# The second FFN's signed column turn: from a TensorE permutation to transfers on chip

## The chip, the cores and the metric

The kernel runs on one core of a Trainium2 chip. The metric is the device time of one execution in microseconds (us), as the median of several runs; lower is better. The times of the kernel before are 634.88, 636.44 and 637.73 us, median 636.44.

Names of engines: PE is TensorE, PEld its weight loads, DVE is VectorE, ACT is ScalarE, POOL is GpSimd, SP is SyncE. SP computes nothing here: it waits and issues DMAs.

## The reference, cut to what matters

The input is x of 16 batches x 128 tokens x 128 features, and a context of the same shape. Four layers follow one another; each adds an attention-like part and then an FFN to x. The change lies in layer 1's FFN, called the second FFN (the first is layer 0's). On the normalized x it computes:

```
o_r, o_i, p_r, p_i = split(out, 4, axis=-1)           # 32 features each
twist(out) = concat([p_r, -p_i, -o_r, o_i])
gf = global_net(mean over tokens of x)                # 1 number per batch
repeat 3 times:
    tf = sigmoid(w4 . gelu(w3 . gelu(w2 . gelu(w1 . out))))   # widths 128, 64, 32, 1
    coupling = 0.1 + adaptive_range * (0.7*gf + 0.3*tf - 0.5) * 2
    out = out + coupling * twist(out)
```

So `twist` is a fixed permutation of the four groups of 32 features with a sign for each, and the coupling is one number for each token. The attention that follows (layer 2's) reads keys and values of the context, which don't depend on x.

## The kernel before, in words

Features lie on the 128 partitions here, tokens along the free axis. `xall` (seen as `xcols`) holds the normalized x as 4 chunks (NC = 4) of 512 columns (CW = 512: 4 batches x 128 tokens). The FFN's loop runs CYCLES = 3 times over the 4 chunks; two chunks make a pair, so there are 6 rounds of a pair each. All engines run their own queues in order and meet by semaphores.

For one round PE does, by line: L1520 the product with w1, once for each of the two chunks (into prob_ps); L1528 the product with w3 for the pair before (into score_ps); L1536 the product with w4 for the pair before, two products with 32 rows each; L1539 the product of the chunk with the constant matrix `C["twist"]`, once for each chunk of the pair before, which moves the groups and puts the signs (into chain_ps); L1544 the product with w2. Their order on PE's queue in round n is L1520 (first chunk), L1528, L1520 (second chunk), L1536 x2, L1539 x2, L1544 x2. Each f32 product of 512 columns shows as two instructions in the trace.

ACT takes each of these out of PSUM: L1564 a Gelu for each chunk, L1571 and L1581 the Gelus behind L1528 and L1544, L1578 a Tanh for each chunk (the sigmoid by its tanh form). Its order in a round is L1564, L1571, L1564, L1578 x2, L1581.

DVE then updates a chunk in three steps: L1492 makes the coupling from the tanh (`tf * sc + acoef`), L1496 multiplies it with the turned chunk in PSUM (`tws = bank[6 + u] * tf`), L1497 adds it to `xcols`. `s_cyc` counts these updates. PE's L1520 for a chunk waits for the update of that chunk in the cycle before. `bit_b1_parts` (L1612 to L1615), four steps on a bias row of the last FFN, runs on DVE once, ahead of the second cycle. After the loop PE transposes the chunks back (L1552), and DVE adds them to `x_sb` (L1100).

SP's queue around this place: for each chunk c, `next_keys_sp(sp, 0, c)` loads the keys of the next attention (6 DMAs of 128 KB, L628, and for c = 2 and 3 one load of values of 432 KB, L633), then `late_sp(sp, 2, c)` stores the keys and values of the attention after that (L503 twice, L613). Then `late_stored` and `queries_sp` follow, which wait for the stores and for the next attention's queries. Slot 2 of the query slots, a part of `wmoe`, is free until those queries are loaded.

Of the kernel before, what the change touches and what calls it, by code (L numbers as in the profile page):

```python
# [7 lines left out]
ALU = mybir.AluOpType  # L8
# [7 lines left out]
P = 128  # L16
# [3 lines left out]
NC = B // CB  # L20
CW = CB * P
# [21 lines left out]
def past(n):  # L43

    return n + 1 + LEAD
# [36 lines left out]
def make_constants():  # L82

    c = {}
    eye = np.eye(P, dtype=np.float32)
    p = np.arange(P)
    c["ident"] = eye

    half, d, place = p // 64, (p % 64) // 8, p % 8
    head = 2 * place + half  # L90
    perm = np.zeros((P, P), np.float32)
    perm[head * HD + d, p] = 1.0
    c["perm"] = perm
    selr = np.zeros((P, 2, P), np.float32)
    for h in range(2):
        for pair in range(2):
            for part in range(2):
                selr[64 * h + 2 * pair + part, pair, :] = 1.0
    c["selr"] = selr.reshape(P, 2 * P)

    angle = 2 * np.pi * (np.outer(p, p) % P) / P
    c["dft"] = np.concatenate([np.cos(angle), np.sin(angle)], 1).astype(np.float32)
    own = (p[:, None, None] % 32 // HD == np.arange(CB)[None, :, None]) & (p[:, None, None] % HD == p[None, None, :] % HD)
    c["sel8"] = own.astype(np.float32).reshape(P, CB * P)

    tw = np.zeros((P, P), np.float32)
    for to, fr, s in ((0, 2, 1), (1, 3, -1), (2, 0, -1), (3, 1, 1)):
        for k in range(32):
            tw[32 * fr + k, 32 * to + k] = s
    c["twist"] = tw  # L110
    c["before"] = (p[:, None] < p[None, :]).astype(np.float32)
    row = p % 32
    c["b1_terms"] = np.stack([-(row % 3 != 0).astype(np.float32) * (row < 5), -(row == 2).astype(np.float32)], 1)
    c["first"] = np.broadcast_to(NE - np.arange(NE, dtype=np.float32), (P, NE))
    c["tile_rows"] = np.broadcast_to(P * np.arange(B, dtype=np.float32), (P, B))
    c["token"] = (P * np.arange(B)[None, :] + p[:, None]).astype(np.float32)
    c["no_token"] = (P * (B + np.arange(NX))[None, :] + p[:, None]).astype(np.float32)
    c["tile_no"] = np.broadcast_to(np.arange(NX, dtype=np.float32), (P, NX))
    return c
# [33 lines left out]
def build_program(nc, I, out):  # L153
    with ExitStack() as ctx:
# [105 lines left out]
        def spare_slot(i):  # L260
            return spare[:, i * B * P:(i + 1) * B * P]

        def as_slot(t):
            return t.bitcast(BF16).rearrange("p (h b t) -> p h b t", h=8, b=CB)
        k_slot = [k_own[:, 0], k_own[:, 1], as_slot(spare_slot(0)), as_slot(spare_slot(1))]
        q_slot = [as_slot(xall[:].rearrange("p b t -> p (b t)")), as_slot(tbuf[:].rearrange("p a n -> p (a n)")),
                  as_slot(spare_slot(2)), as_slot(spare_slot(3))]
        ctxT = spare_slot(4).rearrange("p (c n) -> p c n", c=NC)
        v_out = spare[:, 5 * B * P:5 * B * P + 4 * CB * (H // 2) * VW].rearrange("p (u a w) -> p u a w", u=4, w=VW)
        w_g = sb("w_g", [P, NE])  # L270
# [57 lines left out]
        def item(name, per=1):  # L328
            s = sem(name)
            s_lead.append((s, per))  # L330
            return s
# [41 lines left out]
            sem("s_bit_rs"), sem("s_bit_x_b2"), sem("s_bit_rec_parts"), sem("s_bit_rec_transposed"), sem("s_bit_rec_rows"))  # L373
        s_bqs = sem("s_bit_norm_steps")
        s_w1 = sem("s_w1")
        s_c1, s_g1, s_c2, s_g2, s_c3, s_g3, s_c4, s_g4, s_cyc, s_twp, s_tws = (
            item(f"s_tw_{k}") for k in ("p1", "g1", "p2", "g2", "p3", "g3", "p4", "g4", "cyc", "twp", "tws"))
        s_dve = sem("s_dve")

        block = ctx.enter_context(nc.Block())  # L380
# [1087 lines left out]
        def twist_dve(dve, ch):  # L1468
            st = ST_TWIST

            ar = b_l1[:, 7:8]
            for c in range(NC):
                dve.wait_ge(s_xT, past(tjob(st, c)))
                dve.tensor_reduce(gx[:, 0, c * CB:(c + 1) * CB], xall[:, c * CB:(c + 1) * CB, :], AX.X, ALU.add)
            ch.step(dve.drain())
            dve.tensor_scalar(gx[:, 0, :], gx[:, 0, :], 1.0 / P, None, ALU.mult).then_inc(s_dve1, 1)


            dve.wait_ge(s_act1, ACT1["g3"])
            ch.step(dve.tensor_scalar(acoef[:], gx[:, 3, :], ar, 0.7, ALU.mult, ALU.mult))  # L1480
            ch.step(dve.tensor_scalar(acoef[:], acoef[:], 0.1, None, ALU.add))
            ch.step(dve.tensor_scalar(sc[:, 13:14], ar, 0.3, None, ALU.mult))
            dve.drain().then_inc(s_dve1, 1)
            for y in range(CYCLES):
                if y == 1:
                    bit_b1_parts(dve, ch)
                for c in range(NC):
                    n, u = NC * y + c, c % 2
                    cols = xcols[:, c * CW:(c + 1) * CW]
                    t3 = tf[:, u, :].rearrange("p (b t) -> p b t", b=CB)  # L1490
                    dve.wait_ge(s_g4, past(n))
                    ch.step(dve.scalar_tensor_tensor(out=t3, in0=t3, scalar=sc[:, 13:14],  # L1492
                                                     in1=acoef[:, c * CB:(c + 1) * CB].unsqueeze(2).broadcast_to([P, CB, P]),
                                                     op0=ALU.mult, op1=ALU.add))
                    dve.wait_ge(s_twp, past(n))
                    ch.step(dve.tensor_tensor(tws[:, u, :], bank[6 + u][:], tf[:, u, :], ALU.mult))  # L1496
                    dve.tensor_tensor(cols, cols, tws[:, u, :], ALU.add).then_inc(s_cyc, 1)  # L1497

        def twist_update(dve, ch, c):
            dve_update_chunk(dve, ch, ST_TWIST, c, RP_CORR + 2 * NC + c)  # L1500

        def twist_pe(pe):
            st = ST_TWIST
            for k in range(3):
                pe.wait_ge(s_dve1, DVE1["gmean"]) if k == 0 else pe.wait_ge(s_act1, ACT1[f"g{k}"])
                w = GC[k + 1]
                pe.matmul(bank[5][0:w.shape[1], 0:B], w, gx[0:w.shape[0], k, :], start=True, stop=True).then_inc(s_pe1, 1)
            pe.wait_ge(s_act1, ACT1["g3"])


            pairs = NC // 2 * CYCLES

            def cols(n, k):
                c = 2 * (n % 2) + k
                return xcols[:, c * CW:(c + 1) * CW]

            def first(n, k):
                pe.wait_ge(s_cyc, past(2 * (n - 2) + k))
                pe.wait_ge(s_g1, past(2 * (n - 1) + k))
                pe.matmul(bank[2 + k][:], CN[1], cols(n, k), start=True, stop=True).then_inc(s_c1, 1)  # L1520
            for n in range(pairs + 1):
                m = n - 1
                if n < pairs:
                    first(n, 0)
                if n > 0:
                    pe.wait_ge(s_g2, past(m))
                    pe.wait_ge(s_g3, past(m - 1))
                    pe.matmul(bank[0][0:64, :], CN[3], h2[:], start=True, stop=True).then_inc(s_c3, 1)  # L1528
                if n < pairs:
                    first(n, 1)  # L1530
                if n > 0:
                    pe.wait_ge(s_g3, past(m))
                    pe.wait_ge(s_g4, past(2 * (m - 1) + 1))
                    for k in range(2):
                        r = slice(32 * k, 32 * k + 32)
                        pe.matmul(bank[4 + k][:], CN[4][r, :], h3[r, :], start=True, stop=True).then_inc(s_c4, 1)  # L1536
                    for k in range(2):
                        pe.wait_ge(s_cyc, past(2 * (m - 1) + k))
                        pe.matmul(bank[6 + k][:], C["twist"], cols(m, k), start=True, stop=True).then_inc(s_twp, 1)  # L1539
                if n < pairs:  # L1540
                    pe.wait_ge(s_g1, past(2 * n + 1))
                    pe.wait_ge(s_g2, past(n - 1))
                    for k in range(2):
                        pe.matmul(bank[1][64 * k:64 * k + 64, :], CN[2], h1[:, k, :], start=True, stop=True).then_inc(s_c2, 1)  # L1544
            for c in range(NC):
                u = c % 2
                pe.wait_ge(s_cyc, past(NC * (CYCLES - 1) + c))
                pe.wait_ge(s_g4, past(NC * CYCLES - 1))
                pe.wait_ge(s_xup, bank_used(st, c))
                for k in range(CB):  # L1550
                    b = c * CB + k
                    mm = pe.transpose(bank[2 + u][:, k * P:(k + 1) * P], xall[:, b, :], ident)  # L1552
                mm.then_inc(s_rp, 1)
# [676 lines left out]
        def _(sp):  # L2230
# [29 lines left out]
                late_sp(sp, 1, c)  # L2260
            late_stored(sp, 1)
            for c in range(NC):
                next_keys_sp(sp, 0, c)
                late_sp(sp, 2, c)
            late_stored(sp, 2)
            queries_sp(sp, 1)
            for c in range(2):
# [196 lines left out]
```

## Time and profile before

| | us |
|---|---|
| median of three runs | 636.44 |
| the profiled execution | 636.72 |
| its span (first to last instruction) | 634.9 |
| PE busy / DVE busy / ACT busy | 529.2 / 408.1 / 336.8 |
| the loop, first L1520 to last L1497 (about) | 211.6 to 264.5 |

The profile is one execution. What lies around the span is 636.72 - 634.9 = 1.8 us. "Busy" is the time in which an engine had an instruction in flight. The granted clock is a share of 2.4 GHz: 1.00 is 2.4 GHz, 0.50 is 1.2 GHz; a value between them means that the stretch holds both. The chain of waits is followed back from the last instruction, at each step to what released it, or to the instruction before it on its engine.

### The profile page before, as it was taken

The page shows a single profiled execution, that of the slowest core. Times are in us where ns is not written, and L with a number is a line of the kernel's source. Part 1 is how long each engine was busy: PE and PEld are TensorE (multiplying, and loading weights), DVE is VectorE, ACT ScalarE, POOL GpSimd, SP SyncE. Part 2 cuts the span into 40 slices and gives each one's busy share as a digit, 9 for nine tenths or more (in the row PEclk, how much of TensorE's full clock was granted, in tenths as well). Part 3 has the DMA queues.
Part 4 walks back from the last instruction along what each step waited for, and adds up shares of the span by engine and source line. Part 5 has one row for each costly group of instructions (what it writes and reads, how often), then busy time and mean ns, then how long its engine had stood idle before and what let it go on. Part 6 is the DMA issues. An engine that isn't in the chain of part 4 may idle for free.

```text
span 634.9 us, 14724 instructions
## 1 busy us (share of the span) xinstructions
PE 529.2 (83%) x5433; PEld 349.8 (55%) x5446; DVE 408.1 (64%) x1103; ACT 336.8 (53%) x575; POOL 181.8 (29%) x264
## 2 busy tenths in 40 slices
PE   3774979989789799575999998989995559999786
PEld 3762645657657222223666555579995226655354
DVE  5755759873947265866889545334442748899487
ACT  3663747763443455144777631235552237767896
POOL 3355312341202000130025223603332220444461
PEclk9996879996975699876999899999999578999879
DMA  6299951000539800038624293144112788110001
GB/s 186 59 254 281 206 133 31 3 3 1 159 82 225 212 1 0 1 67 141 121 76 89 48 338 102 50 87 85 52 47 61 155 136 138 33 30 2 2 18 51
DMA packets 46213, 59.74 MB, mean 94 GB/s; under 512 B 9056, under 2 KB 37088, under 8 KB 43840
## 3 DMA queue, kind: packets, MB, share of 16 engines
q1 hardware_dynamic: 42016, 48.03, 32.2%
q0 software_dynamic: 3168, 10.38, 7.2%
q8 instruction: 45, 0.74, 0.5%
q10 hardware_dynamic: 960, 0.40, 0.2%
q14 instruction: 24, 0.20, 0.1%
HBM read 38.91 MB, written 19.88 MB: 93 GB/s over the span
## 4 chain that ended last, share of the span: by engine, by line
PE 58%; DVE 21%; ACT 9%; issue 7%; DMA 3%; SPq 1%; another core or an unknown queue 0%; POOLq 0%; ACTq 0%; POOL 0%; DVEq 0%
PE chain_ps L697 7%; DVE negm L723 5%; PE score_ps L659 4%; PE prob_ps L679 4%; PE prob_ps L471 3%; PE chain_ps L1801 3%; PE score_ps L1794 3%; PE prob_ps L1794 3%; PE prob_ps L684 3%; PE chain_ps L718 3%; PE prob_ps L1520 2%; PE prob_ps L1770 2%; PE prob_ps L1744 2%; PE prob_ps L669 2%; PE chain_ps L713 2%
## 5 line engine op out<-in xcount | busy, mean ns | idle before, releaser
L723 DVE TENSOR_REDUCE negm<-score_ps 128x8 f32<-128x1024 f32 x96 | 117.4, 1223 | 30.1 <-PE score_ps L659 28.8
L811 ACT ACTIVATE probs<-prob_ps 128x1024 f32<-128x1024 f32 x96 | 95.1, 1023 | 7.8 <-PE prob_ps L684 6.6
L1032 POOL TENSOR_TENSOR rstd<-vareps,neg_half 128x4 f32<-128x4 f32 x24 | 24.9, 1037 | 212.9 <-DVE vareps L780 212.9
L697 PE MATMUL chain_ps<-probs,v_in 128*18 128x128 f32 x1536 | 64.4, 287 | 1.3 <-ACT probs L811 1.3
L805 ACT ACTIVATE maxrows<-prob_ps 128x512 bf16<-128x512 bf16 x48 | 28.7, 597 | 38.2 <-PE prob_ps L669 38.1
L697 PEld LDWEIGHTS chain_ps<-probs,v_in 128*18 128x18 f32 x1536 | 35.2, 100 | 16.5 <-issue 7.8
L679 PE MATMUL prob_ps<-maxrows,selb 48*128 48x512 bf16 x192 | 39.3, 406 | 0.0
L1954 POOL DMA_INDIRECT y_dram<-yo,xr x23 | 21.9, 952 | 55.2 <-DVE yo L1888 55.2
L1881 DVE TENSOR_TENSOR tws<-tws,prob_ps 128x512 f32<-128x512 f32 x23 | 15.8, 688 | 27.3 <-PE prob_ps L1794 27.3
L799 ACT ACTIVATE attT<-chain_ps 128x128 f32<-128x128 f32 x48 | 13.3, 277 | 36.0 <-PE chain_ps L713 36.0
L1072 PE MATMUL score_ps<-cst,xn 128*128 128x128 f32 x64 | 13.5, 355 | 18.5 <-DVE xn L1064 16.1
L764 DVE TENSOR_TENSOR x_sb<-x_sb,chain_ps 128x128 f32<-128x128 f32 x48 | 13.8, 288 | 20.3 <-PE chain_ps L718 18.7
L1077 ACT ACTIVATE xT<-score_ps 128x512 f32<-128x512 f32 x12 | 7.2, 596 | 36.0 <-PE score_ps L1072 36.0
L1064 DVE TENSOR_SCALAR xn<-x_sb,mv,rstd 128x128 f32<-128x128 f32 x80 | 24.6, 407 | 0.9 <-PE score_ps L1072 0.8
L1801 PE MATMUL chain_ps<-wmoe,tws 128*128 x184 | 24.5, 276 | 0.6 <-DVE yo L1888 0.6
L659 PE MATMUL score_ps<-k_own,xall 48*128 48x128 bf16 x192 | 12.6, 269 | 14.4 <-DVE negm L723 11.9
L1492 DVE SCALAR_TENSOR_TENSOR tbuf<-tbuf,sc,acoef 128x512 f32<-128x512 f32 x12 | 9.0, 748 | 24.1 <-ACT tbuf L1578 24.1
L1794 PE MATMUL score_ps<-xs,ymask 128*128 128x128 f32 x184 | 24.4, 275 | 0.1
L1794 PE MATMUL prob_ps<-xs,ctx_in 128*128 128x128 f32 x184 | 24.3, 275 | 0.0
L1801 PEld LDWEIGHTS chain_ps<-wmoe,tws 128*128 128x128 f32 x184 | 22.4, 192 | 0.9 <-issue 0.8
L1794 PEld LDWEIGHTS score_ps<-xs,ymask 128*128 128x128 f32 x184 | 22.4, 192 | 0.3 <-issue 0.3
L1794 PEld LDWEIGHTS prob_ps<-xs,ctx_in 128*128 128x128 f32 x184 | 22.4, 192 | 0.0
(360 smaller groups left out, 1294.2 us busy)
## 6 DMA issues: line engine op xcount, KB each, us to landing
qk_parts<-parts SPq DMA_DIRECT2D x48, 192.0 KB, 5.2
wmoe<-qk_parts SPq DMA_DIRECT2D x48, 128.0 KB, 5.6
wmoe<-in_L_ffn_W SPq DMA_DIRECT2D x24, 256.0 KB, 5.7
v_rows<-wmoe SPq DMA_DIRECT2D x12, 432.0 KB, 5.8
v_in<-v_rows SPq DMA_DIRECT2D x12, 432.0 KB, 5.1
wmoe<-qk_parts POOLq DMA_DIRECT2D x24, 128.0 KB, 8.2
k_own<-qk_parts SPq DMA_DIRECT2D x24, 128.0 KB, 4.5
k_own<-qk_parts POOLq DMA_DIRECT2D x12, 128.0 KB, 6.8
```

Source lines behind the costliest of these rows:

```text
L471: pe.matmul(proj(n), w, xs, start=True, stop=True).then_inc(s_proj, 1)
L659: mm = pe.matmul(score_ps[:, half, j * P:(j + 1) * P], q[:, h, :], k[:, h, :], start=True, stop=True)
L679: pe.matmul(prob_ps[pair][:, half, :], selb[r, pair, :], maxrows[r, :], start=True, stop=False)
L697: mm = pe.matmul(chain_of(n)[OW * j:OW * j + 18, pair * P:(pair + 1) * P], w, probs[:, pair, half * 512 + j * P:half * 512 + (j + 1) * P], ...
L723: dve.tensor_reduce(negm[:, n % 2, pair, :], score_ps[:].rearrange("p f (h k) -> p (f h) k", h=GH), AX.X, ALU.max, negate=True).then_inc(s ...
L805: act.activation(maxrows[:], prob_ps[0][:, 0, 0:GH * P // 2].bitcast(BF16), ACT.Copy).then_inc(s_mt, 1)
L811: act.activation(probs[:, pair, :], prob_ps[pair][:].rearrange("p f n -> p (f n)"), ACT.Exp, scale=float(1 / np.sqrt(HD))).then_inc(s_exp, 1)
L1032: pool.tensor_tensor(rstd[:, cs], vareps[:, cs], neg_half[:, 0:CB], ALU.pow).then_inc(s_rstd, 1)
L1064: ins = dve.tensor_scalar(xn[:, u, k, :], x_sb[:, b, :], mv[:, b, 0:1], rstd[:, bass.ds(b, 1)], ALU.subtract, ALU.mult)
L1794: mm = pe.matmul(ps[:, f * P:(f + 1) * P], w[:, u, f * P:(f + 1) * P], xs[:, u, :], start=True, stop=True)
L1801: mm = pe.matmul(bank[7][:, 0:P], gl[:, n % 2, f * P:(f + 1) * P], wslice(e, 2 * FF + f * P, P), start=(f == 0), stop=(f == FK - 1))
L1954: pool.indirect_dma_start(y_dram, bass.IndirectOffsetOnAxis(ap=xr_token[:, n % NR, :], axis=0), yo[:, n % 2, :], None).then_inc(s_placed[n ...
```

## The change

The matrix `C["twist"]` and its 12 products (24 instructions) are gone. In their place SP copies each chunk from `xcols` into a new buffer `turned` (the free query slot 2) with the two halves of 64 partitions exchanged: two DMAs of 64 partitions x 512 f32 (128 KB) each, so that (o_r, o_i, p_r, p_i) becomes (p_r, p_i, o_r, o_i). The signs +, -, -, + go into the coefficients: `turn_sign`, one column, is multiplied into `acoef` and into the scale `sc`. L1496 reads `turned` instead of PSUM and waits for `s_turn[c]`. There are 3 cycles x 4 chunks x 2 = 24 of these DMAs; those of cycle 0 wait for the chunk's columns, those of a later cycle for its update in the cycle before.

`bit_b1_parts` moves from before the second cycle to before the first. The loads of the next keys move on SP's queue from between the stores to between the turns: one chunk's keys ahead of each pair of turns of cycles 1 and 2.

```diff
-    tw = np.zeros((P, P), np.float32)
-    for to, fr, s in ((0, 2, 1), (1, 3, -1), (2, 0, -1), (3, 1, 1)):
-        for k in range(32):
-            tw[32 * fr + k, 32 * to + k] = s
-    c["twist"] = tw
+    c["turn_sign"] = np.where((p // 32 == 0) | (p // 32 == 3), 1.0, -1.0).astype(np.float32)[:, None]
...
+        turned = spare_slot(2).rearrange("p (c n) -> p c n", c=NC)
...
             ch.step(dve.tensor_scalar(acoef[:], acoef[:], 0.1, None, ALU.add))
-            ch.step(dve.tensor_scalar(sc[:, 13:14], ar, 0.3, None, ALU.mult))
+            ch.step(dve.tensor_scalar(acoef[:], acoef[:], C["turn_sign"], None, ALU.mult))
+            ch.step(dve.tensor_scalar(sc[:, 13:14], ar, C["turn_sign"], 0.3, ALU.mult, ALU.mult))
             dve.drain().then_inc(s_dve1, 1)
+            bit_b1_parts(dve, ch)
             for y in range(CYCLES):
-                if y == 1:
-                    bit_b1_parts(dve, ch)
...
-                    dve.wait_ge(s_twp, past(n))
-                    ch.step(dve.tensor_tensor(tws[:, u, :], bank[6 + u][:], tf[:, u, :], ALU.mult))
+                    dve.wait_ge(s_turn[c], 32 * (y + 1))
+                    ch.step(dve.tensor_tensor(tws[:, u, :], turned[:, c, :], tf[:, u, :], ALU.mult))
...
+        def turn_sp(sp, y, c):
+            if y == 0:
+                sp.wait_ge(s_xT, past(tjob(ST_TWIST, c)))
+            else:
+                sp.wait_ge(s_cyc, past(NC * (y - 1) + c))
+            for half in range(2):
+                to, fr = 64 * half, 64 - 64 * half
+                sp.dma_start(turned[to:to + 64, c, :], xcols[fr:fr + 64, c * CW:(c + 1) * CW]).then_inc(s_turn[c], 16)
...
-                    for k in range(2):
-                        pe.wait_ge(s_cyc, past(2 * (m - 1) + k))
-                        pe.matmul(bank[6 + k][:], C["twist"], cols(m, k), start=True, stop=True).then_inc(s_twp, 1)
...
             for c in range(NC):
-                next_keys_sp(sp, 0, c)
                 late_sp(sp, 2, c)
+            for c in range(NC):
+                turn_sp(sp, 0, c)
+            for y in range(CYCLES - 1):
+                for pair in range(2):
+                    next_keys_sp(sp, 0, 2 * y + pair)
+                    turn_sp(sp, y + 1, 2 * pair)
+                    turn_sp(sp, y + 1, 2 * pair + 1)
             late_stored(sp, 2)
```

## Rows read from the trace of the kernel before

**Rows 1.** busy time, share and instructions of each engine, from the page.

```profile
PE 529.2 (83%) x5433; PEld 349.8 (55%) x5446; DVE 408.1 (64%) x1103; ACT 336.8 (53%) x575; POOL 181.8 (29%) x264
```

**Rows 2.** stretches of the second FFN; by engine busy us (x instructions), clock, DMA.

```profile
core 0: us, PE busy (x) PEld busy (x) DVE busy (x) ACT busy (x) POOL busy (x), PEclk, DMA share, GB/s
...
211.50:218.00 6.50, 5.66 (x8) 1.47 (x8) 0.56 (x3) 1.38 (x3) 0.00 (x0) 0.50 1.01 193
...
226.46:233.77 7.31, 7.22 (x19) 1.97 (x19) 4.18 (x7) 4.01 (x7) 0.00 (x0) 1.00 0.00 0
233.77:241.14 7.37, 7.22 (x18) 1.96 (x18) 6.44 (x11) 4.08 (x7) 0.00 (x0) 1.00 0.01 2
```

**Rows 3.** chain of waits through one round of the loop; start us, us, what.

```profile
226.46 1.13 PE prob_ps L1520 x2
227.59 1.00 PE score_ps L1528 x2
228.59 1.11 PE prob_ps L1520 x2
229.70 1.11 PE prob_ps L1536 x4
230.81 0.68 ACT tbuf L1578
...
231.51 0.76 DVE tbuf L1492
...
232.30 0.70 DVE tws L1496
...
233.02 0.70 DVE xall L1497
```

**Rows 4.** chain of waits at the loop's end.

```profile
252.75 1.91 PE chain_ps L1539 x4
254.66 1.06 PE score_ps L1544 x4
...
255.74 0.70 ACT sq L1581
...
260.21 0.76 DVE tbuf L1492
```

**Rows 5.** instructions in order of time; start us, us, what, [idle before].

```profile
224.21 0.75 DVE L1492 SCALAR_TENSOR_TENSOR tbuf<-tbuf,sc,acoef 128x512 f32<-128x512 f32 x1 [12.04 <-ACT tbuf L1578]
...
230.69 1.98 PE L1539 MATMUL chain_ps<-xall,cst 128*128 128x512 f32 x4
...
252.78 1.26 ACT L1578 ACTIVATE tbuf<-prob_ps,b_l 128x512 f32<-128x512 f32 x2 [0.36 <-PE prob_ps L1536]
...
257.12 0.69 DVE L1497 TENSOR_TENSOR xall<-xall,tws 128x512 f32<-128x512 f32 x1
```

**Rows 6.** the step L1520 before the clock rose, same view.

```profile
218.02 2.08 PE L1520 MATMUL prob_ps<-xall,w_cn 128*128 128x512 f32 x2
```

**Rows 7.** the clock around thin PE stretches elsewhere; columns as in rows 2.

```profile
168.00:170.00 2.00, 0.46 (x4) 0.46 (x5) 1.89 (x9) 1.05 (x2) 1.01 (x1) 1.00 0.00 0
285.40:288.80 3.40, 1.04 (x3) 0.19 (x2) 1.24 (x2) 1.37 (x2) 1.04 (x1) 1.00 0.77 154
288.80:292.00 3.20, 1.22 (x16) 0.72 (x16) 1.72 (x2) 0.00 (x0) 0.00 (x0) 0.50 0.71 128
```

**Rows 8.** lines L1496 and L1497; ns min/median/max, first and last start.

```profile
L1496 DVE TENSOR_TENSOR tws<-chain_ps,tbuf x12: 691/691/692, 225.0 to 263.1; 128x512 f32<-128x512 f32 x12
L1497 DVE TENSOR_TENSOR xall<-xall,tws x12: 691/691/694, 225.7 to 263.8; 128x512 f32<-128x512 f32 x12
```

**Rows 9.** SP's queue: start us, us to issue, what, xcount.

```profile
203.82 2.78 SPq L628 DMA_DIRECT2D wmoe<-qk_parts  x6
...
208.40 0.60 SPq L613 DMA_DIRECT2D v_rows<-wmoe  x1
```

**Rows 10.** DMAs of wmoe (keys, values), issued 180 to 300 us; us to landing.

```profile
DMA to landing us min/median/max: 3.1/7.4/12.1
```

More of the change, by code:

```diff
@@ L375, in build_program @@
         s_w1 = sem("s_w1")
-        s_c1, s_g1, s_c2, s_g2, s_c3, s_g3, s_c4, s_g4, s_cyc, s_twp, s_tws = (
-            item(f"s_tw_{k}") for k in ("p1", "g1", "p2", "g2", "p3", "g3", "p4", "g4", "cyc", "twp", "tws"))
+        s_c1, s_g1, s_c2, s_g2, s_c3, s_g3, s_c4, s_g4, s_cyc = (
+            item(f"s_tw_{k}") for k in ("p1", "g1", "p2", "g2", "p3", "g3", "p4", "g4", "cyc"))
+        s_turn = [sem(f"s_turned{c}") for c in range(NC)]
         s_dve = sem("s_dve")
@@ L1481, in twist_dve @@
             ch.step(dve.tensor_scalar(acoef[:], acoef[:], 0.1, None, ALU.add))
-            ch.step(dve.tensor_scalar(sc[:, 13:14], ar, 0.3, None, ALU.mult))
+            ch.step(dve.tensor_scalar(acoef[:], acoef[:], C["turn_sign"], None, ALU.mult))
+            ch.step(dve.tensor_scalar(sc[:, 13:14], ar, C["turn_sign"], 0.3, ALU.mult, ALU.mult))
             dve.drain().then_inc(s_dve1, 1)
+            bit_b1_parts(dve, ch)
             for y in range(CYCLES):
-                if y == 1:
-                    bit_b1_parts(dve, ch)
                 for c in range(NC):
                     n, u = NC * y + c, c % 2
-                    cols = xcols[:, c * CW:(c + 1) * CW]
                     t3 = tf[:, u, :].rearrange("p (b t) -> p b t", b=CB)
@@ L1494, in twist_dve @@
                                                      op0=ALU.mult, op1=ALU.add))
-                    dve.wait_ge(s_twp, past(n))
-                    ch.step(dve.tensor_tensor(tws[:, u, :], bank[6 + u][:], tf[:, u, :], ALU.mult))
+                    dve.wait_ge(s_turn[c], 32 * (y + 1))
+                    ch.step(dve.tensor_tensor(tws[:, u, :], turned[:, c, :], tf[:, u, :], ALU.mult))
+                    cols = xcols[:, c * CW:(c + 1) * CW]
                     dve.tensor_tensor(cols, cols, tws[:, u, :], ALU.add).then_inc(s_cyc, 1)
+        def turn_sp(sp, y, c):
[6 more added lines that the diff above has]
+                sp.dma_start(turned[to:to + 64, c, :], xcols[fr:fr + 64, c * CW:(c + 1) * CW]).then_inc(s_turn[c], 16)
         def twist_update(dve, ch, c):
```

## The prediction

> **What bounds the kernel now.** I began with the busy shares: PE works 529.2 us of 634.9, more than any other engine [rows 1], so taking work from PE looks like taking time. The share is an average over stages, so I went to the stretches of the second FFN next. In the rounds of its loop PE is busy 7.22 of 7.31 us at the full clock, DVE 4.18, ACT 4.01, and nothing moves by DMA [rows 2]. That again says PE. The chain of waits says otherwise, and it is the view that decides. One round of it runs from L1520 at 226.46 over L1528, L1520 and L1536, then ACT's L1578, then DVE's L1492, L1496 and L1497, to L1520 at 233.77 [rows 3]: 1.13 + 1.00 + 1.11 + 1.11 + 0.68 + 0.76 + 0.70 + 0.70 = 7.19, and 0.12 between the steps makes the 7.31. L1539, the step that goes, isn't in it. It starts at 230.69 and takes 1.98 us [rows 5], just while ACT and DVE do the last four steps (230.81 to 233.72, 2.91 us); with L1544 behind it PE is done when DVE is. So PE's row and the chain are of the same length here: PE is full, but with two products that nobody waits for any longer than the chain lasts. Only at the loop's end, where no L1520 follows, does L1539 stand in the chain, with 1.91 us at 252.75, ahead of L1544 [rows 4].
>
> **The change, part by part.**
>
> *The products go: the five rounds between the loop's fill and its last round.* Without L1539 PE does L1544 at once and then stands still for some 1.9 us, until DVE's L1497 frees the next L1520. No step of [rows 3] is removed or shortened. Gain 0. What would be late next if the chain were shorter isn't asked, since it isn't. In the other direction the gain is bounded by 1.98 us for each such round.
>
> *The products go: the last round.* L1544 could start at 252.75 instead of 254.66 and end 1.91 us earlier. ACT's L1581 behind it, now at 255.74 [rows 4], would be free to go at 253.8; but ACT has its two L1578 until 252.78 + 1.26 = 254.04 [rows 5], so it starts at about 254.08. The gain is 255.74 - 254.08 = 1.66 us, not 1.91. From there L1528, L1571, L1536, L1578 and L1492 follow as before, the last at 260.21 - 1.66 = 258.55. Does DVE have the room? It ends the pair before at 257.12 + 0.69 = 257.81 [rows 5], so yes. The three DVE steps of both chunks and the update of x_sb stand directly behind and move with it: 1.66 us. The last L1539 pair lies beside L1578 and L1492 and gives nothing more.
>
> *`bit_b1_parts` moves.* Its round takes 7.37 us against 7.31 [rows 2], so it costs 0.06 us now, though DVE is busy 2.26 us more in it. It moves into the 12.04 us in which DVE waits for the first L1578 [rows 5], and the extra step on acoef goes there too; if that cover were gone both would cost some 2.5 us. Gain 0.06.
>
> *L1496 reads SBUF instead of PSUM.* The trace has no such instruction with this tile, but its neighbour L1497 has the same shape with both inputs in SBUF: 691 ns, and L1496 itself 691 [rows 8]. I take 0. The bound to both sides is 3 ns (691 to 694) x 7 such steps in the chain, 0.02 us.
> The Trainium skill (VectorE: DVE Perf Modes, "The TRN2 errata") gives VectorE a fixed part of 58 cycles for an SBUF source and 120 for a PSUM source. By it the step would be shorter by 62 cycles at the 0.96 GHz given there, an estimate of 0.06 us each, and the sum would be larger by 0.45 us. The two rows that read differently placed inputs at the same 691 ns speak against that.
>
> *The 24 turns.* SP has issued its last store of the stage at 208.40 + 0.60 = 209.00 [rows 9]; without the key loads in front it isn't later. Eight DMAs follow for cycle 0. At 2.78 us for six of 128 KB [rows 9] they are issued by about 212.7. Landing: no DMA from SBUF to SBUF is in the trace. The nearest rows are loads of the same size and of values, 3.1 at least, 7.4 in the middle, 12.1 at most [rows 10]. L1496 needs the first chunk at about 225.0, the L1492 before it starts at 224.21 [rows 5]; the issue of that chunk's two ends by 210, so even 12.1 lands it at 222.1. In later cycles a chunk's turn may be issued when its update ends (first chunk: 226.42) and is needed two rounds later by L1496, at 232.30 + 7.37 = 239.67: 13.2 us. SP is held in order by the key loads in between: 2.78 us for six, and about 0.45 more with the values, against the 7.3 us of a round, so it reaches each wait before or when it opens; issue takes 0.9. At the middle of the rows a turn is there 4 us or more early; at 12.1 it is on the edge, and for the third chunk of the last cycle it is late: its update ends three rounds after 226.42, at 248.4, L1496 wants it at 260.97 [rows 4] less the gain of 1.66, which leaves 10.9, and 10.0 behind the issue, 2.1 less than 12.1. I take 0, the middle; the bound is a loss of 2.1, and no gain.
>
> *The key loads move.* 24 DMAs of keys and 2 of values go from 187 to 209 us to the loop. The attention that needs them starts its first scores near 289 us, 40 us behind their last issue. On the old place DMA was busy with a share near 1, but none of the waits on PE, ACT or DVE there ended on a DMA. Gain 0 on both sides; the loss, if DMA in the loop slowed the engines, is bounded by the same L1520 form beside a DMA share of 1.01 [rows 2]: there it took 2.08 us [rows 6], which the clock of 0.50 alone explains. The constants are 64 KB shorter, at the start, and hidden: 0.
>
> Sum: 1.66 + 0.06 = 1.72 us. The profiled execution took 636.72, so 635.0 in its terms; it lies 0.28 above the median 636.44. From the median: **634.7 us**.
>
> **The rivals.**
>
> *The clock falls in the loop (slower side).* PE's work of 7.22 us in a round is what keeps it at 1.00 now. The new round holds 7.22 - 1.98 = 5.2 us and one empty piece of 1.9. For the fall: after 1.04 us of work in 3.40 the clock went to 0.50 [rows 7]; around the new gap the emptiest 3.4 us hold 1.5. Against: 0.46 us of work in 2.00 went by at 1.00 [rows 7], so 1.5 us of standing still alone isn't enough. The place lies between the rows. The price: L1520 takes 2.08 instead of 1.12 [rows 3, 6], 0.95 more, and the chain of a round has four such PE steps, 3.8 us for a whole round at 1.2 GHz. Once low for half a round to a whole one, it costs 1.9 to 3.8 and the kernel ends at 636.6 to 638.5, no change. It decides from more than 4.9 us on (3.2 of the bound, 1.7 of the gain), that is from 1.3 rounds: low in two rounds 640.6, in all five 653.7. I price this rival at 642.
> The Trainium skill (TensorE: Matmul & The Clock Gate, "HAM oscillation — how this bites in real kernels") tells of a kernel whose waits between bursts of matmuls let the clock fall again for each burst. That is this rival in its worst form, 653.7; that the place lies between the rows above leaves it open.
>
> *PE was the bound after all (faster side).* If the chain's tie at 233.7 hides that PE's queue is what releases L1520, each of five rounds loses up to 1.98 us: 636.44 - 9.9 - 1.7 = 624.8. For it: 7.22 of 7.31 busy. Against: the chain's own sum closes to 7.31 without L1539, and L1520 has a wait on DVE that ends when it starts.
>
> *The turns come late.* 2.1 us is lost at the last cycle, or somewhat more where DMAs queue in both: 636.8 to 638.
>
> *The gain at the end isn't there* (another wait takes its place on ACT or DVE): 636.4.
>
> **How the numbers follow.** What a measurement of this kernel can tell from no change is about 0.5%, 3.2 us: 633.3 to 639.6. Forecast as worked out 0.46; clock low once, still no change, 0.22; clock low in two or more rounds 0.11; PE the bound, wholly or in part, 0.08; turns late 0.06; no gain at the end 0.07. Faster: the 0.08 and 0.09 of the forecast, whose own range by the runs' spread (634.9 to 637.7) is 632.5 to 637. Slower: the 0.11 and 0.04 of the case before it. Same: the rest, 0.68. The range 632.0 to 641.0 leaves out the wholly PE-bound case and the clock low in more than two rounds.
>
> **What would show it.** The starts of L1492: if each round is still 7.3 us and only the last is 1.7 shorter, the sum is right. PE's clock in the loop: below 1.00 after 224 us shows the rival, with L1520 near 2.1 us. L1496 with idle time ended by a DMA shows late turns; more than 691 ns shows a dearer source. The forecast is wrong if the rounds get shorter than 7.2 us, or longer than 7.5.

## The result: 0.8% slower, where 0.3% faster was forecast

The changed kernel takes 642.05 us (median of 32 runs) against 636.77 us for the kernel before (32 runs beside it): ratio 1.0082, 95% interval 1.0055 to 1.0109. The forecast was 634.7 us, with a range of 632.0 to 641.0. The time lies 1 us above the range, and "slower" had a chance of 0.15. Two causes came out of the experiments, neither of them in the forecast's sum: TensorE's clock falls where the products are missing, and every SBUF buffer behind the constants now lies at another address. Medians here hold all executions, while ratios and their intervals leave out those more than 1.5% above the fastest of their kernel, so the two needn't agree to the last digit.

The profiled execution after took 639.06 us, its span is 637.0. The page has, as in [rows 1], the busy time of each engine, and the granted clock in 40 slices:

```profile
PE 525.1 (82%) x5409; PEld 349.1 (55%) x5422; DVE 408.6 (64%) x1104; ACT 335.9 (53%) x575; POOL 181.9 (29%) x264
...
PEclk9987899996976688655999999999999578999879
```

The 24 product instructions are gone (5433 to 5409), and at the 1.98 us for four of [rows 5] they were 11.9 us of PE (6 x 1.98). PE's busy time fell by only 4.1: other products got slower. The mean granted clock fell from 0.898 to 0.882.

Stretches of the second FFN after the change, columns as in [rows 2]. These show where the clock falls, and the last round between (253.30 to 260.10):

```profile
core 0: us, PE busy (x) PEld busy (x) DVE busy (x) ACT busy (x) POOL busy (x), PEclk, DMA share, GB/s
...
226.00:229.40 3.40, 3.40 (x4) 0.65 (x4) 0.88 (x2) 1.37 (x2) 0.00 (x0) 0.50 0.71 167
249.90:253.30 3.40, 3.40 (x6) 0.91 (x6) 0.53 (x1) 1.30 (x3) 0.00 (x0) 0.50 0.94 132
253.30:260.10 6.80, 4.11 (x14) 0.76 (x12) 4.42 (x7) 3.87 (x7) 0.00 (x0) 1.00 0.47 125
260.10:304.50 44.40, 29.29 (x165) 14.59 (x168) 27.25 (x77) 12.98 (x19) 8.53 (x5) 0.50 0.47 81
```

Before, the rounds of the loop were at 1.00 ([rows 2] show two of them). Now the clock is at 0.50 (1.2 of 2.4 GHz) twice inside it, and from the loop's last round on for 44.4 us, through the norm and the next queries.

One round of the chain of waits in that first fall, to be laid beside [rows 3]; start us, us, what:

```profile
224.85 1.12 PE prob_ps L1527 x2
225.98 1.84 PE score_ps L1535 x2
227.82 1.87 PE prob_ps L1527 x2
229.69 1.11 PE prob_ps L1543 x4
230.80 0.68 ACT tbuf L1582
231.50 0.76 DVE tbuf L1489
232.28 0.70 DVE tws L1493
233.01 0.70 DVE xall L1495
233.75 1.12 PE prob_ps L1527 x2
```

The steps are those of before, in the same order and each with its old length, but for the two that run at the low clock: 1.84 for 1.00, and 1.87 for 1.11. That is 1.60 us, and the round takes 8.90 instead of 7.31.

The order in time on PE shows what it did before each fall (start us, us, what, idle time before and what ended it):

```profile
224.85 1.12 PE L1527 MATMUL prob_ps<-xall,w_cn 128*128 128x512 f32 x2 [2.07 <-DVE xall L1495]
225.91 1.91 PE L1535 MATMUL score_ps<-sq,w_cn 128*64 128x512 f32 x2
227.75 1.94 PE L1527 MATMUL prob_ps<-xall,w_cn 128*128 128x512 f32 x2
...
248.37 1.13 PE L1527 MATMUL prob_ps<-xall,w_cn 128*128 128x512 f32 x2 [2.00 <-DVE xall L1495]
249.42 1.53 PE L1535 MATMUL score_ps<-sq,w_cn 128*64 128x512 f32 x2
250.89 2.08 PE L1527 MATMUL prob_ps<-xall,w_cn 128*128 128x512 f32 x2
```

PE stands still for 2.0 us where L1539 stood [rows 5], waiting for DVE's last step. The same 2.00 us stand ahead of L1527 at 233.75 and 241.06, and there the clock stays full. So the place is marginal: of four equal gaps two tip the clock and two don't.
The Trainium skill (TensorE: Matmul & The Clock Gate, "A second HAM failure mode: psum-queue depth-cycling") describes a kernel in which PE idles briefly between groups of matmuls so often that its clock swings between the two levels. The trace agrees: gaps of 2.0 us in rounds of 7.3, and rounds at either level. Carried over to this kernel, that is the slower course.

The stages side by side, from the starts of L1492 (L1489 after), the first w1 product (L1520, L1527 after), the first update of x_sb behind the loop, and the start of DVE's first maximum over scores in the attention behind it (L723, L721 after); us:

| stage | before | after |
|---|---|---|
| rounds of the loop | 7.30, 7.37, 7.31, 7.31, 6.71 | 8.90, 7.30, 7.30, 8.86, 4.90 |
| loop, to the x_sb update | 52.88 | 54.52 |
| behind the loop, to the next attention | 25.10 | 28.80 |

Behind the loop the price is in one step. The chain of waits of the kernel before, the first product of each of the four projections of queries; start us, us, what:

```profile
271.85 2.09 PE prob_ps L471 x2
...
276.85 1.98 PE prob_ps L471 x2
...
281.22 1.03 PE prob_ps L471 x2
...
284.64 1.03 PE prob_ps L471 x2
```

and of the kernel after, same view:

```profile
271.51 2.09 PE prob_ps L469 x2
...
276.51 2.09 PE prob_ps L469 x2
...
281.51 2.09 PE prob_ps L469 x2
...
286.51 2.09 PE prob_ps L469 x2
```

Before, the clock comes back by the third; after, it doesn't, and the smaller products and transposes between them are slow too: 3.7 us.

What the forecast had right shows in the same trace. Lines L1493 (ns min/median/max) and L1504, the turns, with their time to landing:

```profile
L1493 DVE TENSOR_TENSOR tws<-wmoe,tbuf x11: 691/691/692, 223.4 to 260.6; 128x512 f32<-128x512 f32 x11
...
L1504 SPq DMA_DIRECT2D wmoe<-xall x24: 461/597/1342, 206.1 to 251.0; - x24
...
DMA to landing us min/median/max: 2.2/3.1/8.1
```

L1493 reads the turned chunk from SBUF in the 691 ns of [rows 8], the turns land in 3.1 us at the median (2.2 to 8.1), where the loads of [rows 10] had 7.4 (3.1 to 12.1), and no L1493 waits on one.

### The profile page after: what moved, and what is told of

It reads as the page before. It is cut to its first block, busy times and chain, and to the rows that moved or that the text cites. A ratio compares the mean times of both kernels' runs of the same rounds, so it can differ in the third digit from the quotient of the medians.

```text
span 637.0 us, 14699 instructions
## 1 busy us (share of the span) xinstructions
PE 525.1 (82%) x5409; PEld 349.1 (55%) x5422; DVE 408.6 (64%) x1104; ACT 335.9 (53%) x575; POOL 181.9 (29%) x264
## 4 chain that ended last, share of the span: by engine, by line
PE 58%; DVE 22%; ACT 9%; issue 6%; DMA 3%; SPq 1%; another core or an unknown queue 0%; POOLq 0%; ACTq 0%; POOL 0%; DVEq 0%
PE chain_ps L695 6%; DVE negm L721 6%; PE score_ps L657 4%; PE prob_ps L677 3%; PE prob_ps L469 3%; PE chain_ps L1805 3%; PE score_ps L1798 3%; PE prob_ps L1798 3%; PE prob_ps L1527 3%; PE prob_ps L682 3%; PE chain_ps L716 2%; PE prob_ps L1774 2%; PE prob_ps L1748 2%; PE chain_ps L1749 2%; PE prob_ps L667 2%
## 5 line engine op out<-in xcount | busy, mean ns | idle before, releaser
L721 DVE TENSOR_REDUCE negm<-score_ps 128x8 f32<-128x1024 f32 x96 | 117.4, 1223 | 29.1 <-PE score_ps L657 27.7
L695 PE MATMUL chain_ps<-probs,v_in 128*18 128x128 f32 x1536 | 63.1, 282 | 2.7 <-issue 1.4
L1489 DVE SCALAR_TENSOR_TENSOR tbuf<-tbuf,sc,acoef 128x512 f32<-128x512 f32 x12 | 9.0, 748 | 25.2 <-ACT tbuf L1582 25.2
L1527 PE MATMUL prob_ps<-xall,w_cn 128*128 128x512 f32 x24 | 17.7, 839 | 8.4 <-DVE xall L1495 8.1
```

The costliest lines, as they stand in the source:

```text
L695: mm = pe.matmul(chain_of(n)[OW * j:OW * j + 18, pair * P:(pair + 1) * P], w, probs[:, pair, half * 512 + j * P:half * 512 + (j + 1) * P], ...
L721: dve.tensor_reduce(negm[:, n % 2, pair, :], score_ps[:].rearrange("p f (h k) -> p (f h) k", h=GH), AX.X, ALU.max, negate=True).then_inc(s ...
```

## The experiments

### The changed kernel again, and three edits for the clock

The unedited kernel ran once more beside them (`again`). Each ratio below is against the kernel before, timed on the same chip as the edit. There were three such groups, each on its own chip: `again`, `fill1`, `before_none` and `old_place` (before 634.14 us); `after_pad`, `before_32`, `fill1_pad` and `fill_more` (635.0); `before_64`, `fill_more_8`, `old_place_pad` and `before_keys` (634.91).

> The changed kernel, unedited, beside the kernel before and the edits on one chip, as the mark for them. Both theories: slower than before by 3 to 8 us (ratio 1.005 to 1.012). Clock theory: in the profile at least one round of the loop shows L1527 or L1535 near 2 us and a round of 8.5 to 11 us instead of 7.3. DMA theory: the same without a fall of the clock, with steps of DVE or PE that wait for a turn or last longer.

Measured: 644.11 us, ratio 1.014 (1.0084 to 1.0196). The rounds are 8.85, 7.31, 7.30, 8.91, 4.90, the loop 54.23, behind it 28.80: the same two rounds fall in another execution.

**`fill1`** puts one product whose result nobody reads into each full round, where the turning ones stood in time:

```diff
                         pe.matmul(bank[1][64 * k:64 * k + 64, :], CN[2], h1[:, k, :], ...)
+                    if 0 < n < pairs - 1:
+                        pe.matmul(bank[6][:], ident, C["sel8"], start=True, stop=True)
```

> One f32 product of constants (identity x 512 columns, about 1.0 us, into a free bank, nobody reads it) behind L1548 in rounds 1 to 4, where PE now stands still for 2.0 us. Clock theory: the clock stays at 1.00 in the loop, every full round is 7.3 us, the kernel ends 1 to 2 us below the kernel before (ratio 0.997, near 635) and 5 to 7 us below the changed one. DMA theory: the transfers are all still there, so it stays at 1.005 to 1.012 against before.

Measured: 636.91 us, 1.0039 (1.0006 to 1.0071); against `again` it gains some 1%. All full rounds are back at 7.3, the loop takes 48.86. The filler halves the gap and the clock holds. So the clock is what made rounds longer, and not the transfers, which are all still there. Two rounds of it, columns as above:

```profile
core 0: us, PE busy (x) PEld busy (x) DVE busy (x) ACT busy (x) POOL busy (x), PEclk, DMA share, GB/s
228.07:235.37 7.30, 6.36 (x16) 1.57 (x16) 4.17 (x7) 3.90 (x6) 0.00 (x0) 1.00 0.76 144
235.37:242.68 7.31, 6.36 (x16) 1.58 (x17) 4.18 (x7) 3.90 (x6) 0.00 (x0) 1.00 0.99 160
```

But the expected gain (0.997) didn't come: 0.4% over before stays. The loop is 4.0 us shorter than that of before (1.8 in the last round, the rest in the loop's fill, where the clock rose sooner in this execution), and behind it are 26.53 against 25.10 us; something else had to cost.

**`before_none`** is the kernel before, without the products and without L1496's wait for them. The chunk isn't turned in it, L1496 reads what lies in PSUM. No transfer, key load or constant of the change is in it.

```diff
-                    for k in range(2):
-                        pe.wait_ge(s_cyc, past(2 * (m - 1) + k))
-                        pe.matmul(bank[6 + k][:], C["twist"], cols(m, k), ...).then_inc(s_twp, 1)
...
-                    dve.wait_ge(s_twp, past(n))
```

> The kernel before with the 12 turning products left out and L1496 reading what the bank holds (the turn isn't computed); no turn DMAs, key loads in their old place. Clock theory: the loop now has the same empty piece on PE, so rounds with a low clock appear, and the time is that of the changed kernel, 640 to 643 against 636 to 637 (ratio 1.004 to 1.010). DMA theory: nothing is left to disturb, only the gain of the last round stays, 634.7 (0.997).

Measured: 638.46 us, 1.0046 (1.0002 to 1.009). Its windows (columns as above) have the fall of the changed kernel, with next to no DMA in it:

```profile
core 0: us, PE busy (x) PEld busy (x) DVE busy (x) ACT busy (x) POOL busy (x), PEclk, DMA share, GB/s
225.00:228.40 3.40, 3.40 (x5) 0.79 (x4) 1.14 (x2) 1.37 (x2) 0.00 (x0) 0.50 0.02 5
```

Rounds 8.85, 7.37, 7.30, 8.91, 4.90, loop 54.19, behind it 28.80. Taking 12 products out of the kernel before gives the changed kernel's loop: 0.04 us less than in `again`, 0.33 less than in the main comparison. It also has the 7.37 where the changed kernel has 7.30: that is `bit_b1_parts`, whose move gained the 0.06 forecast.

**`old_place`** is the changed kernel with two such fillers where L1539 stood, behind the products of L1543, in every round.

```diff
+                    for k in range(2):
+                        pe.matmul(bank[6 + k][:], ident, C["sel8"], start=True, stop=True)
```

> The changed kernel with two f32 products of constants in the place where the turning products stood, in all six rounds; nobody reads them. PE's work is that of the kernel before, the transfers are those of the changed kernel. Clock theory: like the kernel before, ratio 0.998 to 1.002, rounds of 7.3 us, the last one 6.7 as before. DMA theory: 1.005 to 1.012.

Measured: 637.6 us, 1.005 (1.0015 to 1.0084). The loop takes 52.87 and what is behind it 25.08, as before (52.88 and 25.10). The stages in which the kernels differ are all back, and yet it is slower than before by 0.5%. So the rest isn't in the second FFN.

### Where the buffers lie

In `old_place` only one thing was left that reaches beyond the second FFN: `twist` had 128 columns in the block of constants, `turn_sign` has one, and SBUF buffers are laid one behind another. In the changed kernel each one behind the constants lies 480 bytes ahead of its old place: `ctx_in`, the buffer for a chunk of the context, starts at byte 40,416 of each partition instead of 40,896.

**`after_pad`** is the changed kernel with `turn_sign` repeated to 128 columns, of which the first is used; the buffers are back in their old places.

```diff
-    c["turn_sign"] = np.where(...).astype(np.float32)[:, None]
+    c["turn_sign"] = np.repeat(np.where(...).astype(np.float32)[:, None], P, 1)
```

> The changed kernel with the sign column repeated to 128 columns (only the first is used), so that the constants have their old width and every buffer behind them its old address; all else unedited. Two causes are told apart. Placement theory (the buffers behind the constants moved by 480 bytes, which costs 1 to 4 us in transfers, ahead of the first attention above all): 2 to 4 us below the changed kernel, so ratio 1.006 to 1.010 against before; the first maximum (negm) near 57 us instead of 59 to 60; the rest that stays is the clock. Transfer theory (the turns and the moved key loads cost it): no difference from the changed kernel, 1.010 to 1.014.

Measured: 640.05 us, 1.007 (1.0031 to 1.0109). That is less than the 1.014 of `again`, but not clearly less than the 1.0082 of the main comparison. Two rounds of the loop fell again (the first and the third); behind the loop it took 26.77, so the clock came back sooner here. Alone it settles nothing.

**`before_32`** is the kernel before with 8 constant columns that nobody reads. Buffers move on by 32 bytes, the load of constants is 4 KB longer, and nothing else changes.

```diff
+    c["unused"] = np.zeros((P, 8), np.float32)
```

> The kernel before with 8 unused columns of constants (4 KB more to load), which move every buffer behind the constants by 32 bytes and do nothing else. Placement theory: 1 to 4 us slower than before (ratio 1.003 to 1.006), the first maximum at 58.5 to 60 us. Transfer theory: the same as before, 1.000, first maximum near 57.

Measured: 637.09 us, 1.0049 (1.0011 to 1.0087), with loop 52.53 and 25.23 behind it. A kernel with not one instruction more is slower by half a per cent.

**`fill1_pad`** is `fill1` with the wide `turn_sign`.

> Both repairs: one f32 product of constants behind L1548 in rounds 1 to 4, and the constants at their old width. If clock and placement are the two causes and the transfers cost nothing, this shows the gain of the forecast: ratio 0.997 (0.994 to 1.000), some 3 us below the kernel with the product alone. Transfer theory: 1.004 as with the product alone.

Measured: 633.37 us, 0.9985 (0.9954 to 1.0016), where `fill1` had 1.0039. A round of it on PE; start us, us, what, idle before:

```profile
224.87 1.12 PE L1527 MATMUL prob_ps<-xall,w_cn 128*128 128x512 f32 x2 [1.01 <-DVE xall L1495]
225.93 1.07 PE L1535 MATMUL score_ps<-sq,w_cn 128*64 128x512 f32 x2
226.98 1.12 PE L1527 MATMUL prob_ps<-xall,w_cn 128*128 128x512 f32 x2
228.04 1.13 PE L1543 MATMUL prob_ps<-ctx_in,w_cn 32*128 32x512 f32 x4
229.10 1.08 PE L1548 MATMUL score_ps<-tbuf,w_cn 128*64 128x512 f32 x4
230.10 1.12 PE L1550 MATMUL chain_ps<-cst 128*128 128x512 f32 x2
232.17 1.13 PE L1527 MATMUL prob_ps<-xall,w_cn 128*128 128x512 f32 x2 [0.94 <-DVE xall L1495]
```

L1550 is the filler: 1.12 us in a gap that DVE sets anyway. The gap that is left is 0.94 to 1.01 us, and 7.30 is the round. Its loop takes 50.91 us and what is behind it 26.66.

**`before_64`** repeats `before_32` with 16 columns instead of 8, to see whether any move costs or only some.

> The kernel before with 16 unused columns of constants, so that every SBUF buffer behind the constants lies 64 bytes further on; no instruction differs but the width of one load. With 8 such columns (32 bytes) it took 1.0049 [1.0011, 1.0087]. Theory: what costs is a place that is an odd multiple of 32 bytes from the old one. Then 64 bytes cost nothing: ratio 0.998 to 1.002, the load of ctx_in in the chain 6.2 to 6.7 us, first L721 of the first attention at 56.8. Rival A: any move from the old addresses costs: ratio 1.003 to 1.008, ctx_in 7.4 or more, first L721 near 59.5. Rival B: the cost is that of more bytes of constants in front of the first loads: 16 columns then cost twice what 8 did, 1.010. Landmarks after the loop of the second FFN stay as before (loop 52.9, from its end to the next attention's first L721 25.1).

Measured: 632.95 us, 0.998 (0.9939 to 1.0021). A move by 64 bytes costs nothing that shows. By the time, the two rivals, any move and more bytes of constants, fall. The marks in the profile didn't come as expected: the load of `ctx_in` takes 7.21 us where 6.2 to 6.7 was expected, and the first maximum of the first attention is at 59.3 where 56.8 was, which is nearer to the rival's 59.5.

**`old_place_pad`** is `old_place` with the wide `turn_sign`.

> old_place (two products per round where the turning ones stood, turn by DMA, key loads in the loop) with turn_sign in 128 columns, so buffers at their old places. It has every transfer of the change and neither the missing work of PE nor the shifted buffers. Theory: the two causes are all: 0.998 to 1.002 of before, loop 52.9, behind it 25.1, first L721 at 56.6 to 57.5. Rival: the transfers (24 turns, key loads spread over the loop) have a cost of their own that the sums hid: 1.003 to 1.006, with more time in the loop or in the attention behind it.

Measured: 633.48 us, 0.9973 (0.9939 to 1.0007). With the gap filled and the buffers in place, all 24 turns and the moved key loads together cost nothing. Here too the first maximum, at 58.9, missed the 56.6 to 57.5 expected.

Pairs that differ in the placement alone. On the left the buffers are 32 bytes further on or 480 ahead, on the right in their old places or 64 bytes further on:

| +32 or -480 bytes | ratio | in place, or +64 bytes | ratio |
|---|---|---|---|
| `before_32` | 1.0049 | `before_64` | 0.998 |
| `old_place` | 1.005 | `old_place_pad` | 0.9973 |
| `fill1` | 1.0039 | `fill1_pad` | 0.9985 |
| after, `again` | 1.0082, 1.014 | `after_pad` | 1.007 |

All four go one way, the first three by 0.5 to 0.8%, some 3 to 5 us; in the fourth, `after_pad` lies only 0.1% under the main comparison and 0.7% under `again`. The two sides of a pair ran on different chips, each against before on its own, and the intervals of a single pair nearly touch or overlap (1.0011 to 1.0087 and 0.9939 to 1.0021 in the first); it is the repetition that carries the reading. And it carries it for few places: +32 and -480 differ by 512 bytes, as do +64 and the -448 of `fill_more_8` below. So within 512 bytes three places were measured, 0 and +64 without a cost and +32 with one. That every odd multiple of 32 costs isn't shown. Where this time is, the profiles show in part only. The chain of waits before the first attention has a load of the context in it (start us, us, what). The kernel before:

```profile
31.44 6.50 DMA ctx_in<-in_ctx
```

`before_64`:

```profile
31.44 7.21 DMA ctx_in<-in_ctx
```

`before_32`:

```profile
31.45 7.54 DMA ctx_in<-in_ctx
```

after:

```profile
31.29 7.41 DMA ctx_in<-in_ctx
```

Over all kernels of this study this load takes 7.41 to 7.91 us in the five of the left side, and 6.18 to 7.21 in the nine others. That is about 1 us. The first maximum of the first attention comes at 58.7 to 60.3 in the five and at 56.6 to 59.6 in the others, which overlap. For the other 2 to 4 us single profiles are too uneven: the first attention, from its first to its last maximum, takes 66.1 to 74.2 us in them. So the placement's price is shown by the timed runs, and at most one place of it by the profiles; where the rest lies and why it costs isn't shown.
The Trainium skill (DMA: Bandwidth & Descriptors, "How a descriptor splits into AXI transactions") says that a transfer that doesn't start on a multiple of 256 bytes fetches from the multiple below it and pays for the bytes in front. The section tells this of the bytes that are read, and `ctx_in` is where the load writes. If the rule held there as well, the old place of `ctx_in` (40,896, which is 192 above such a multiple) should be worse than that of `before_64` (0 above), and nearly as bad as that of the changed kernel and of `before_32` (224 above both). The runs differ: `before_64` at 0.998 isn't clearly better than the old place, and only the places 224 above are slower.

### The loads alone, and the best version

**`before_keys`** has the key loads of the change, between the loop's waits, in the kernel before.

> The kernel before with only the next keys' loads moved: issued by SP between the chunk waits of the loop instead of ahead of it. Products and constants as before. Theory: 0.998 to 1.002, stages as before, since no engine waits on them in either place. Rival: DMA traffic moved out of 187 to 209 us frees the loads in front of the loop, so a gain of up to 0.3%; or traffic in the loop or late keys cost up to 0.3%: 1.003, seen as a longer loop (over 53.2) or a wait on a key load in the attention behind.

Measured: 634.46 us, 1.0015 (0.9977 to 1.0053); loop 52.66, behind it 24.98. No cost and no gain, as forecast.

**`fill_more`** is `fill1_pad` with fillers behind the loop as well, three ahead of the transposes of chunk 2 and one ahead of chunk 3.

```diff
             for c in range(NC):
+                for k in range((0, 0, 3, 1)[c]):
+                    pe.matmul(bank[6][:], ident, C["sel8"], start=True, stop=True)
```

> As the one before, with three more products of constants ahead of the transposes of chunk 2 and one ahead of those of chunk 3 behind the loop, where PE stands still for 3 and 1 us. Clock theory: the clock keeps 1.00 longer behind the loop, and the way from the loop's end to the first maximum of the next attention, 25 to 29 us so far, becomes 1 to 4 us shorter: ratio 0.991 to 0.997. If the low clock there comes from the stretches further behind, no difference from the kernel without them.

Measured: 634.72 us, 0.9955 (0.9912 to 0.9998). Loop 48.99, behind it 24.62.

**`fill_more_8`** is the same with the narrow `turn_sign` and 8 unused columns, which puts the buffers 448 bytes ahead of their old places, a multiple of 64.

> fill_more (the changed kernel with one product per round and four behind the loop) with turn_sign in one column and 8 unused columns behind it: buffers lie 448 bytes ahead of their old places, where the change alone puts them 480 ahead, and the constants are 61 KB shorter than before. Theory: 448 is a multiple of 64, so it is as good as the old place: like fill_more, 0.9955 against before (0.992 to 0.999), first L721 at 56.6 to 57.5. Rival A: any other place than the old costs 0.5%: 1.000 to 1.002, first L721 at 59 to 60. Clock in the loop as in fill_more: rounds of 7.3, loop 49 to 51, behind it 24.6 to 26.7.

Measured: 635.58 us, 0.9975 (0.9935 to 1.0015). Its interval holds 1, so the move by 448 bytes shows no cost; but `fill_more` itself expected 0.991 to 0.997, and neither interval tells the two kernels apart. In the profiled execution, a long one of 639.51 us, the clock stayed low behind the loop (28.50 us), so four fillers there don't hold it each time. Whether anything is gained isn't shown: `fill_more` has 0.9955 only without the five slowest of its 12 executions, and the median of all 12 is 634.72 against 635.0 (0.9996). The change can be made harmless, and no more than that is settled.

## Why the prediction was wrong

**What bounds the kernel:** right. L1539 wasn't in the chain of a full round, and the rounds at full clock are 7.30 as before. *PE was the bound after all* is refuted by them.

**The products go, the five rounds between; "Gain 0": this step failed.** The chain was read rightly and the 1.9 us of standing still were foretold (2.0 measured). What failed was to leave the clock's answer to them out of the sum: two of those rounds cost 1.60 and 1.55. The forecast had this as a rival, weighed the place between rows that kept the clock and rows that lost it [rows 7], and gave 0.22 to one round low and 0.11 to more. The runs went the way of the 0.11 each time the gap was left open (after, `again`, `before_none`, `after_pad`). [rows 7] show single thin places; four equal gaps one behind another (five in the forecast's count) are as many chances to fall, and that would have been a reason to give more than one fall a higher chance.

The rival's price was mis-sized as well, in both directions. Its own sum holds a slip: two rounds at 3.8 us on 634.7 are 642.3 and not 640.6, so by its price the case of two low rounds lay outside the range of 632.0 to 641.0 that was meant to hold it. That this 642.3 is nearly the measured 642.05 is luck, as the parts show. Within a round only two PE steps are slow, not four, so 1.6 instead of 3.8 us. Behind the loop it had nothing, and 3.7 us are there. Together 1.60 + 1.55 + 3.70 = 6.85, less the 1.81 of the last round, 5.04. By the stages of the table it is 1.64 + 3.70 = 5.34 us, 0.8% of the time (the loop's fill, ahead of the first L1489, is 0.37 longer, and `bit_b1_parts` gives 0.07 back); `before_none`, timed, has 0.46% (0.02 to 0.9) for about the same.

**The products go, the last round: 1.66.** Right: 4.90 instead of 6.71, so 1.81. But what comes behind has a price that the step didn't count: around the last round PE is busy 4.11 of 6.80 us (from 253.30), and at 260.10 the clock falls for 44.4 us. `before_none` shows the same 4.90 and 28.80. The short last round is a part of it: `fill1` and `fill1_pad` have it too, with no fallen round ahead, and take 26.53 and 26.66 behind the loop, 1.4 to 1.6 more than before. What decides between these and the 28.80 isn't shown: `after_pad` has fallen rounds and 26.77, `fill_more_8` has none and 28.50.

**`bit_b1_parts`, L1496 from SBUF, the turns, the key loads: 0.06, 0, 0, 0.** All right: 7.30 for 7.37; 691 ns; turns in 2.2 to 8.1 us where up to 12.1 was feared; `before_keys` 1.0015 and `old_place_pad` 0.9973.

**"The constants are 64 KB shorter, at the start, and hidden: 0": this step failed.** It priced the load's bytes (the 8 KB more of `before_64` cost nothing that shows), and not that a shorter block moves all that lies behind it. In the three clear pairs that cost 0.5 to 0.8%, and it was no rival either.

The sum from the runs: clock 0.5% (`before_none`) to 1.0% (`again` against `fill1`), with 0.8% by the stages and the last round's gain in it; placement 0.5 to 0.8%; the rest 0. That makes 1.0 to 1.8%, against 1.4% measured in `again` and 0.8% in the main comparison. The latter is under the sum: the clock's stages alone would fill it, and how it divides between the two causes isn't shown. The sign came out wrong because a mechanism whose place was known was left out of the sum, and a second one wasn't seen.

## What to carry to other kernels

Before taking "free" work from PE ask what it keeps up: write down PE's standing still per round after the change, count how often it repeats, and look at what comes behind the loop, where a low clock is inherited. If PE's work isn't on the chain, an idle product in its place can be free: here one of 1.1 us in each round cost nothing (`fill1_pad`). When a change alters the size of a buffer, pad it so that the others stay where they are, or measure an unchanged kernel with only the shift; otherwise half a per cent of placement can be read as an effect of the edit.

## What the runs showed of the hardware that was not expected

- A gap of 2.0 us on PE in a round of 7.3 came with a fall of the clock in two of four rounds, in each of four profiles; with gaps of 0.94 to 1.02 us it held in all (`fill1`, `fill1_pad`, `fill_more`, `fill_more_8`).
- The fall is paid later as well: 44.4 us at 0.50 from the loop's end on, against a return of the clock by the third query projection before; 3.7 us. Not each time: `after_pad` paid 1.7.
- Moving SBUF buffers by 32 bytes took 637.09 us, and by 64 bytes 632.95, against 635.0 and 634.9 for the kernel before.
- Transfers from SBUF to SBUF of 128 KB landed in 3.1 us (median), issued in 0.60 us. Beside them and the key loads, at a DMA share of 0.76 and 0.99, the rounds of `fill1` took 7.30 and 7.31 us as before.
